# Products of constants on TensorE in the first step of a transformer kernel, and a narrower wait before its first transposition

**Trace summary.** The page is one execution under the profiler, slowest core; times in us unless marked ns, Lnnn a source line. Parts: engine busy times, 40 slices in busy tenths (PEclk is TensorE's granted clock), DMA queues, the critical chain, the costliest instruction groups (busy, mean ns, idle before and its releaser), DMA issues.

```text
span 1011.4 us, 19563 instructions
## 1 busy us (share of the span) xinstructions
PE 928.5 (92%) x6686; PEld 746.3 (74%) x6687; DVE 591.8 (59%) x1365; ACT 318.6 (32%) x634; POOL 360.7 (36%) x451
## 2 busy tenths in 40 slices
PE   3899998999999999999999889998999999999996
PEld 3578777877987887788779689998995555555553
DVE  5366676677667676766676445733533555555554
ACT  3043234233423432442334144433441111111110
POOL 3041232333233222413341330570104665666553
PEclk9589999999999999999999979998999999999998
DMA  7021231121313121312222122699403222222221
GB/s 187 13 42 33 85 74 32 50 67 31 73 41 73 31 65 49 70 33 53 61 42 43 43 84 73 172 176 244 159 32 94 84 83 83 86 86 83 83 82 39
DMA packets 67708, 76.72 MB, mean 76 GB/s; under 512 B 9873, under 2 KB 53586, under 8 KB 67666
## 3 DMA queue, kind: packets, MB, share of 16 engines
q1 hardware_dynamic: 59682, 55.64, 22.7%
q0 software_dynamic: 7984, 20.53, 7.0%
HBM read 45.79 MB, written 21.96 MB: 67 GB/s over the span
## 4 chain that ended last, share of the span: by engine, by line
PE 53%; issue 15%; DVE 12%; POOL 11%; ACT 3%; DMA 3%; SPq 1%; DVEq 0%; POOLq 0%; ACTq 0%
PE bank L1183 10%; PE bank L1185 9%; PE bank L1184 9%; PE bank L1207 6%; PE bank L1227 4%; PE bank L1230 4%; POOL x2b L494 3%; PE bank L1248 3%; PE bank L1484 2%; DMA x3t<-scratch_xt 2%; DVE st L822 2%; PE bank L1256 2%; POOL hh L499 2%; POOL sx L499 1%; DVE xm L1145 1%
## 5 line engine op out<-in xcount | busy, mean ns | idle before, releaser
L1484 PE MATMUL bank<-ew,qt 128*128 x312 | 140.6, 594 | 0.8 <-ACT qt L684 0.6
L822 DVE TENSOR_TENSOR st<-bank,cs 128x512 f32<-128x512 f32 x128 | 83.3, 683 | 38.4 <-PE bank L1207 38.4
L1484 PEld LDWEIGHTS bank<-ew,qt 128*128 128x128 f32 x312 | 56.4, 191 | 57.1 <-issue 57.1
L1183 PE MATMUL bank<-y2t_hi,w_hi 128*128 128x256 f32 x256 | 77.8, 304 | 12.7 <-DVE y2t_lo L863 12.7
L1183 PE MATMUL bank<-sx_hi,sgu_hi 128*128 128x256 f32 x256 | 75.1, 293 | 11.1 <-DVE act_x L990 8.6
L428 POOL TENSOR_TENSOR ve_a<-mv_a,eps_i 128x2 f32<-128x2 f32 x16 | 3.1, 196 | 223.3 <-DVE mv_a L723 223.3
L1501 PEld LDWEIGHTS bank<-ew,st 128*128 128x128 f32 x312 | 59.3, 193 | 30.9 <-issue 24.5
L451 POOL TENSOR_TENSOR ht_lo<-ht_x,ht_hi 128x512 fp32r<-128x512 f32 x64 | 81.6, 1307 | 0.5 <-ACT ht_hi L609 0.4
L1501 PE MATMUL bank<-ew,st 128*128 x312 | 75.9, 387 | 3.5 <-DVE st L1116 3.5
L1183 PE MATMUL bank<-w_hi,ht_hi 128*128 128x256 f32 x256 | 78.5, 306 | 0.0
L1207 PE MATMUL bank<-qx,kt_hi 64*128 64x512 f32 x256 | 59.4, 460 | 18.2 <-DVE st L822 13.7
(11 more groups left out here) (208 smaller groups left out, 2428.7 us busy)
## 6 DMA issues: line engine op xcount, KB each, us to landing
qx<-q_hl SPq DMA_DIRECT2D x128, 64.0 KB, 2.4
xin<-in_L_attn_inputs SPq DMA_DIRECT2D x16, 256.0 KB, 2.7
xr<-in_L_attn_inputs SPq DMA_DIRECT2D x16, 256.0 KB, 3.2
scratch_hy<-hh SPq DMA_DIRECT2D x16, 256.0 KB, 2.2
scratch_xn<-xm SPq DMA_DIRECT2D x16, 256.0 KB, 2.6
scratch_xt<-x3t SPq DMA_DIRECT2D x16, 256.0 KB, 3.1
scratch_hy<-xin SPq DMA_DIRECT2D x16, 256.0 KB, 3.6
ew<-in_L_ffn_rt_gate SPq DMA_DIRECT2D x8, 512.0 KB, 11.1
```

What stands on the lines that cost most here:

```text
L822: nc.vector.tensor_tensor(st[j % 4][:, :, :], (S0, S1)[j % 2][:, :].rearrange("p (h n) -> p h n", h=G), causal.rearrange("p (a n) -> p a n ...
L1183: mm(dst, a[0], b[0], start=start, stop=False)
L1484: ins = mm(bank[2 * par + a][:, :], xst[par][:, c, :], w[:, c, :], start=(c == 0), stop=(c == KC - 1))
```

**Old kernel.**

| what | value |
|---|---|
| median of 3 runs | 1005.92 us (1000.53 to 1007.52) |
| profiled execution, its own time | 1013.14 us |
| its span in the profile | 1011.4 us |
| TensorE matmul busy | 928.5 us (92%) |
| VectorE busy | 591.8 us (59%) |
| GpSimd busy | 360.7 us (36%) |
| ScalarE busy | 318.6 us (32%) |
| chain that ended last, by engine | PE 53%, issue 15%, DVE 12%, POOL 11%, ACT 3%, DMA 3% |
| granted TensorE clock, 25.84 to 45.31 us | 0.50 |
| granted TensorE clock, 45.31 to 53.40 us | 0.50 |
| granted TensorE clock, 66.00 to 100.00 us | 1.00 |
| granted TensorE clock, whole span | 0.968 |

**Task.**

```python
def attn(inputs):                     # inputs = layernorm(x)
    y = layer_norm(inputs, ln1_scale, ln1_bias)
    q, k, v = y @ wq, y @ wk, y @ wv  # 16 heads of 16
    pq, pk = relu(q) + 1e-3, relu(k) + 1e-3
    num = pq . cumsum_j<=i(pk_j v_j^T)
    den = pq . cumsum_j<=i(pk_j)
    x2 = (num / den) @ wo + inputs
    return x2 + gelu(layer_norm(x2) @ w1 + b1) @ w2 + b2

def ffn(h):                           # h = layernorm(x after attn)
    e = argmax(h @ gate_w); s = sigmoid(max(h @ gate_w))
    shared = (silu(h @ sh_gate) * (h @ sh_up)) @ sh_down
    routed = (silu(s*h @ rt_gate[e]) * (s*h @ rt_up[e])) @ rt_down[e]
    return shared + routed

x = x + layernorm(attn(layernorm(x)))
x = x + layernorm(ffn(layernorm(x)))
```

**Patch.** A helper `warm` multiplies the identity by the first 512 columns of the constants' tile into a whole bank, n times. It is called six times, all in the first step or ahead of it. The load of the constants gets a semaphore of its own, and TensorE waits for that one alone before z's first transposition; VectorE waits for both.

```diff
-            "c_load w_load xr_ld ...
+            "cs_ld c_load w_load xr_ld ...
-        C_LOADS, W_LOADS = 6, 8
+        C_LOADS, W_LOADS = 5, 8
-            sp.dma_start(cs[:, :], cst[:, 0:C_TILE]).then_inc(s_["c_load"], 16)
+            sp.dma_start(cs[:, :], cst[:, 0:C_TILE]).then_inc(s_["cs_ld"], 16)
...
+            dve.wait_ge(s_["cs_ld"], 16)
             dve.wait_ge(s_["c_load"], 16 * C_LOADS)
...
+            def warm(bk, n):
+                for _ in range(n):
+                    mm(bk[:, :], ident, cs[:, 0:512], start=True, stop=True)
...
                 if f:
+                    if not late(k, 1):
+                        warm(S0, 5)
                     pe.wait_ge(s_["expanded"], 128 * (k + 1))
                     pe.wait_ge(s_["kl_done"], k + 1)
                     score(k, 0)
                     if m:
                         w1_part(k, 3, f)
+                    else:
+                        pe.wait_ge(s_["qt_done"], k + 1)
+                        warm(R1, 2)
                     score(k, 1)
...
                 if f:
+                    if not m:
+                        warm(R1, 2)
                     pe.wait_ge(s_["norm"], 4 * k + 4)
...
                     turn(two(R1), av).then_inc(s_["pe_att"], 1)
                 if ahead:
                     z_turn(k + 1)
                 if f and m:
                     w2_part(1, range(TAIL))
                 if f:
+                    if not m:
+                        pe.wait_ge(s_["masks"], 8 * k + 8)
+                        warm(S0, 2)
                     pe.wait_ge(s_["al_done"], k + 1)
...
-            pe.wait_ge(s_["c_load"], 16 * C_LOADS)
+            pe.wait_ge(s_["cs_ld"], 16)
+            warm(S0, 1)
             z_turn(0)
+            warm(S0, 3)
             for k in range(4):
                 step(k, k % 2, True, k >= 1, k >= 2, True)
```

More of the change, by code:

```diff
@@ L218, in build @@
         names = (
-            "c_load w_load xr_ld expanded zeroed sh_w ex_w tnum_ld "
+            "cs_ld c_load w_load xr_ld expanded zeroed sh_w ex_w tnum_ld "
             "small_c pool_c x2b_done htl_done rs_x rs_a rs_y rs_h "
```

**Estimate beforehand.** TensorE's own work at clock 0.50 was taken to bound the first step; 11 + 1 - 2.5 = 9.5 us, taken as 9, gave 1005.9 - 9 = 997 us, 8 in 10 between 991 and 1003.

**Effect.** The edit hardly moved the run time (-0.39%).

| | before | with the change |
|---|---|---|
| median | 1007.45 us (22 runs, 1000.53 to 1013.82; the 3 known ahead are among them) | 1002.92 us (22 runs, 998.90 to 1008.60) |
| profiled execution, its own time | 1013.14 us | 1002.02 us |
| its span | 1011.4 us | 1000.2 us |
| granted clock, whole span | 0.968 | 0.988 |

The ratio to before is 0.9961, 95% interval 0.9943 to 0.9979: faster by 0.4%, where 0.9% was forecast. The two traces differ by far more than the medians, 11.2 us against 4.5. That difference is the matter of this study.

A forecast was written before the change was run, and what follows sets the result against it.

The forecast's parts named there:

- the 11 us: First step, first score to end of wo: about 24.9 us of TensorE's work shrinks by a factor of 0.56.
- TensorE's work in the first step runs at half clock, from the first score to the end of wo.: From 25.84 to 53.63 us TensorE's own work bounds the first step at granted clock 0.50, about 24.9 of 27.8 us.
- About 11 us of TensorE's work goes, 1 us earlier for qx, 2.5 us back for overruns, 9 in all.: First step: 11 + 1 - 2.5 = 9.5 us saved, taken as 9 for gaps that may still lower the clock.
- 1005.9 - 9 = 997.: Whole kernel: the 9 us saving taken from 1005.9 us gives the forecast time of 997 us.
- The shift should reach the end.: Behind the first step: what follows is bound by TensorE, so the 9 us saving should last to the end.
- The five products fit the wait for qx.: First step, before qx: five added products at 0.9 us each, 4.5 us, fit the 4.3 us wait.
- The earlier transposition of z brings nothing, as VectorE is busy with xn.: Ahead of q: transposing z earlier gains nothing, since its scaling waits for VectorE, busy with xn.
- The strongest way to slower: the clock drops in spite of the products.: First step: gaps between groups still drop the clock, products take 1.8 us each, 1018 us; slower by over 1%: chance 0.06.

The follow-up runs named there:

- the two repeats: The kernel before and the changed kernel, each profiled again with no edit: medians 1002.72 and 998.79 us, ratios to before 0.9995 and 0.9964.

**Why the prediction was wrong in size.**

The forecast was 997 us, 0.9% faster; measured were 1002.92 us against 1007.45, 0.4% faster. The main cause of the gain is the one forecast: the added products fill the waits of the first step, the wait for qx (the spread q) above all, and TensorE's granted clock stays at 1.00 (2.4 GHz) where it fell to 0.50 (1.2 GHz). From 18 to 66 us the two traces of before held 34.1 and 17.2 us at half clock, the two of the change 0 and 3.4.

The step that failed is the size of one term, the 11 us that were to go from TensorE's work between the first score and the end of wo (the last product of the attention). It was worked out from 27.8 us there, as if every execution ran them at half clock. In the first trace of before it did; before profiled again took 22.6 us. The change took 20.3 and 19.6 us, near the 19.3 that the forecast comes to (27.8 less the 11, plus 2.5 for products that outlast their waits). So the changed kernel's first step was forecast well, and what it was compared with was one of the slowest executions of before.

- "TensorE's work in the first step runs at half clock, from the first score to the end of wo." True of the first trace, but not of the typical execution. With the narrower wait alone, which leaves the clock to itself, the time at half clock was 10.4 us in one trace and 34.1 in another. In 60 executions of before timed beside the experiments the whole-span granted clock had a median of 0.980, and only 4 were at 0.971 or less; the first trace had 0.968. The mean was 0.979 for the 27 runs beside the change and 0.987 with it, which is 2 x 0.008 x 1000 = 16 us less at half clock, not 34. At the 0.31 us that a us at half clock cost in the traces, an estimate gives 5 us, near the 3.9 us measured there (1002.72 to 998.79). What makes the half clock last longer in one execution than in another stays open.
- "About 11 us of TensorE's work goes, 1 us earlier for qx, 2.5 us back for overruns, 9 in all." Between the two first traces this held: the second step's kk (VectorE's pass over the keys) came 9.2 us earlier, and the scores that read qx 1.2 us earlier (25.84 to 24.61), which the four products ahead of q bring: with them, but without the five ahead of the wait, those scores start at 24.58. The overruns (how long a pair of products ends after what TensorE waits for is ready) were 0 + 0.9 + 0.8 = 1.7 us, since the first pair was hidden behind other work of VectorE, and 0.5 + 0.9 + 0.8 = 2.2 us with the change profiled again. Between the two repeats the third step's kk came only 4.7 us earlier (87.60 to 82.95), against 10.7 between the first traces.
- "1005.9 - 9 = 997." Here the saving of one execution was taken from the median of others. The profiled execution took 1013.14 us, 7 us above the median. Its own time less the saving, 1013 - 9 = 1004 us, is what that trace supports. It is nearer to the 1002.92 measured, partly by luck, as the median of before moved too, from 1005.92 (3 runs) to 1007.45 (22).
- "The shift should reach the end." It did: 10.7 us at the third step's kk, 10.6 at the sixteenth, 11.2 at the end of the two first traces. That a later stage gave it back was the rival; the time behind the third step's kk was 917.6 to 918.3 us in two traces of before and 912.6 to 917.8 in two of the change.
- "The five products fit the wait for qx." They did, with 0.7 us left. With these five left out alone, the wait of 5.0 us dropped the clock again and the kernel took 1001.69 us against 998.79 beside it. With the last two pairs left out alone it took 998.10 us, 0.5% below before, so nothing was lost. The four products ahead of q and the first pair were not left out by themselves.
- "The earlier transposition of z brings nothing, as VectorE is busy with xn." VectorE was at xn up to 10.8 us in both first traces, and with the narrower wait alone q's first product stayed at 13.5 us; two timings gave ratios of 1.0051 and 0.9986, so no gain is shown, and the difference between the two stays open.
- "The strongest way to slower: the clock drops in spite of the products." It didn't in two traces up to 52 us.

The Trainium skill, "TensorE: Matmul & The Clock Gate", Part 1: The HAM clock gate, says that the number of slow matmuls at a kernel's start is run-variable for the same kernel, and puts the cost of the ramp at under 1% of a typical span. These traces agree that the slow time varies, here behind a wait inside the kernel: by the third step two traces of one kernel were 8.4 us of some 1000 apart, which is 0.8%.

**What to carry to other kernels.**

Before a saving is taken from a trace, compare the profiled execution's time and whole-span clock with those of the other runs (here 1013.14 us against a median of 1005.92, and 0.968 against 0.980): a saving read there belongs to that execution, and is subtracted from its time. Work that only keeps TensorE busy can pay at a wait of some us that starts a long serial stretch (here the 4 to 5 us for qx); at waits of 1 us it cost about what it saved, since it overran them.

**What the runs showed of the hardware.**

- After a wait of 4.3 us the half clock lasted 30.7 us in two traces, with TensorE busy 86, 100 and 86% of the three stretches of 10 us behind it. After a wait of 4.0 us it lasted 10.2 us, and after one of 3.6 us 10.4. What decides between them is not shown.
- After a wait of 5.0 us with two added products behind the first scores, and no gap between them, it lasted 6.8 us (0.09 x 2 x 6 + 5 + 0.02 x 2 x 17).
- After the same wait of 2.4 us for the second step's kk, the clock fell for 3.4 us in one trace of the change and stayed at 1.00 in the other. Such a stretch between the second and the third step's kk went with 1.2 to 1.5 us (32.3 to 32.6 us from the one to the other, against 31.1).
- At the very start the granted clock reads 1.00 although the products run slow: in before, the 256-column products of q, k and v follow each other at 0.21 us up to 17.9 us and at 0.12 us behind it, with 1.00 printed for both. The whole-span clock therefore misses this part.
